# Seven products of the feed-forward summed in banks behind ScalarE copies, x rounded on ScalarE, output additions moved ahead of the sums of h

## The edit

x for the next batch is rounded on ScalarE in four parts, in the place where it added the bias to x1, and the bias is added after the first rounding of h. VectorE does the output additions `out(b - 1, 0)` and `out(b - 1, 1)` ahead of the first split and sum of h. The seven products come in another order, and three of them are added in PSUM onto sums that are already there: ScalarE copies the first product to a second bank (`copy_u1`) and the sum in that bank to a third (`copy_u2`), where the sums u2 and u3 on VectorE and three additions on GpSimd were. The sum terms of h have buffers of their own, banks and halves of queries are assigned anew, and the waits follow. Blank lines are left out of the diff.

```diff
--- before.py
+++ after.py
@@ -45,9 +45,12 @@
 W11, W12, W22, S1, S2, S3, S4 = range(7)
-PRODUCTS = [(W11, 0, 0, False), (S1, 1, 1, False), (S2, 2, 2, False), (S3, 3, 3, False),
-            (W12, 0, 0, True), (W22, 1, 3, True), (S4, 2, 1, True)]
+PRODUCTS = [(W11, 0, 0, False), (S1, 1, 1, False), (S2, 2, 2, True), (W12, 0, 0, True),
+            (S3, 3, 3, True), (S4, 2, 1, True), (W22, 1, 3, True)]
 PLACES = [0, 1, 3, 2, 0, 1, 2]
@@ -154,6 +157,9 @@
         def block_of(t, i, j):
             return t[:, 2 * i:2 * i + 2, HALVES[j]]
+        def queries_of(t, i, j):
+            return t[:, 2 * i:2 * i + 2, HALVES[1 - j]]
         def as_block(t):
             return t.rearrange("p (c q) -> p c q", c=2)
@@ -162,9 +168,8 @@
         w2_whole = [block_of(w2T, 0, 0), block_of(w2T, 1, 0), block_of(w2T, 1, 1)] + w2_sums
-        h_first, h_next = as_block(inv_sum[:, :]), block_of(hT, 0, 1)
-        h_whole = [block_of(hT, 0, 0), h_first, h_first, h_next, block_of(hT, 1, 0), block_of(hT, 0, 0), block_of(hT, 1, 1)]
-        u1, u2, u3 = as_block(probs[:, 2, :]), as_block(probs[:, 0, :]), as_block(probs[:, 1, :])
+        h_first, h_second, h_third = as_block(attnT[:, :]), as_block(inv_sum[:, :]), queries_of(hT, 0, 1)
+        h_whole = [queries_of(hT, 0, 0), h_first, h_second, h_third, queries_of(hT, 1, 0), queries_of(hT, 0, 0), queries_of(hT, 1, 1)]
         k_kept = nc.dram_tensor("k_kept", (BATCHES, 3, PROJ, KEYS), fp32, kind="Internal").ap()
@@ -190,10 +195,11 @@
         out_banks = [odds, late[1], late[0], odds]
-        wo_banks = [late[0], late[1], early[2], odds]
-        half_banks = [[late[0], evens, odds, late[1]], [early[2], early[0], early[3], early[1]]]
+        wo_banks = [early[2], early[3], late[1], odds]
+        down_banks = [early[0], early[1], late[1], late[0]]
+        half_banks = [[evens, odds, early[2], early[3]], [late[1], early[0], early[1], late[0]]]
         masks_loaded = sem("masks_loaded")
@@ -287,11 +293,9 @@
         h_late_split = sem("h_late_split")
         x1_biased = sem("x1_biased")
         corner_begun = sem("corner_begun")
+        side_begun = sem("side_begun")
         u1_copied = sem("u1_copied")
-        u2_done = sem("u2_done")
-        u3_done = sem("u3_done")
-        x2_begun = sem("x2_begun")
-        corner_done = sem("corner_done")
+        u2_copied = sem("u2_copied")
         down_mm = sem("down_mm")
         x2_done = sem("x2_done")
         late_score_mm = sem("late_score_mm")
@@ -510,8 +514,8 @@
             def split_x(n, p):
-                pool.wait_ge(x_rounded, n)
                 for c in range(CHUNKS):
+                    pool.wait_ge(x_rounded, CHUNKS * (n - 1) + c + 1)
                     nc.gpsimd.tensor_tensor(xT_lo[:, c, :], xT[p][:, c, :], xT_hi[:, c, :].bitcast(fp32), SUB).then_inc(x_split, 1)
                 pool.wait_ge(x_split, CHUNKS * n)
@@ -529,16 +533,7 @@
                     pool.wait_ge(h_summed, 3 * b + 3)
                     pool.wait_ge(h_split, 3 * b + 1)
-                    nc.gpsimd.tensor_tensor(block_of(hT, 0, 0), block_of(hT, 1, 0), h_next, SUB).then_inc(h_last_summed, 1)
-                def begin_x2(n, i, j):
-                    if n == 0:
-                        pool.wait_ge(u2_done, b + 1)
-                    nc.gpsimd.tensor_tensor(block_of(x2T, i, j), u2, block_of(x1T, i, j), ADD).then_inc(x2_begun, 1)
-                def finish_corner():
-                    pool.wait_ge(u3_done, b + 1)
-                    nc.gpsimd.tensor_tensor(block_of(x2T, 1, 1), block_of(x2T, 1, 1), u3, ADD).then_inc(corner_done, 1)
+                    nc.gpsimd.tensor_tensor(queries_of(hT, 0, 0), queries_of(hT, 1, 0), h_third, SUB).then_inc(h_last_summed, 1)
                 if not has_late:
                     for c in range(CHUNKS):
@@ -572,9 +567,6 @@
                     pool.wait_ge(keys_split, b + 1)
                     for n in range(4, 7):
                         split_late_h(n)
-                    begin_x2(0, 1, 0)
-                    begin_x2(1, 0, 1)
-                    finish_corner()
                 if has_early:
                     for c in range(CHUNKS):
                         pool.wait_ge(x1_rounded, CHUNKS * a + c + 1)
@@ -681,8 +673,22 @@
                     nc.scalar.copy(as_block(hT_hi[:, PLACES[n], :]), h_whole[n]).then_inc(h_rounded, 1)
                 def copy_u1():
                     act.wait_ge(down_mm, 7 * b + 1)
-                    nc.scalar.copy(u1, as_block(early[0][:, :])).then_inc(u1_copied, 1)
+                    nc.scalar.copy(down_banks[2][:, :], down_banks[0][:, :]).then_inc(u1_copied, 1)
+                def copy_u2():
+                    if has_next:
+                        act.wait_ge(q_rows_split, a + 1)
+                    if not first:
+                        act.wait_ge(out_done, CHUNKS * (b - 1) + 3)
+                    act.wait_ge(down_mm, 7 * b + 3)
+                    nc.scalar.copy(down_banks[3][:, :], down_banks[2][:, :]).then_inc(u2_copied, 1)
+                def round_x():
+                    act.wait_ge(x_loaded[p], 16 * (pair + 1 + p))
+                    for c in range(CHUNKS):
+                        nc.scalar.copy(xT_hi[:, c, :], xT[p][:, c, :]).then_inc(x_rounded, 1)
                 def bias_x1():
                     for c in range(CHUNKS):
@@ -770,14 +776,15 @@
                 relu(0)
                 if first:
                     round_w2(6)
-                bias_x1()
+                if has_next:
+                    round_x()
                 if not first:
                     round_late_probsT(b - 1)
                 if has_early:
                     copy_maxima()
                 relu(1)
                 round_h(0)
-                round_h(1)
+                bias_x1()
                 relu(2)
                 if has_early:
                     for i in range(4):
@@ -786,6 +793,7 @@
                 if has_early:
                     for i in range(4, HEADS):
                         exp(i)
+                round_h(1)
                 round_h(2)
                 if has_early:
                     part_evens()
@@ -796,8 +804,10 @@
                 if has_next:
                     round_q(a + 1, late[0])
                 copy_u1()
-                for n in range(4, 7):
-                    round_h(n)
+                round_h(4)
+                round_h(5)
+                copy_u2()
+                round_h(6)
                 if has_early:
                     round_attn(0)
                     round_attn(1)
@@ -866,7 +876,7 @@
                 def round_x():
                     dve.wait_ge(x_loaded[p], 16 * (pair + 1 + p))
-                    nc.vector.tensor_copy(xT_hi[:, :, :], xT[p][:, :, :]).then_inc(x_rounded, 1)
+                    nc.vector.tensor_copy(xT_hi[:, :, :], xT[p][:, :, :]).then_inc(x_rounded, CHUNKS)
                 def maxima(i):
                     t, half = i % TILES, i // TILES
@@ -883,14 +893,13 @@
                     if n == 0:
                         dve.wait_ge(h_done, CHUNKS * b + 2)
-                        nc.vector.tensor_tensor(h_first, h_next, block_of(hT, 0, 0), SUB).then_inc(h_summed, 1)
+                        nc.vector.tensor_tensor(h_first, h_third, queries_of(hT, 0, 0), SUB).then_inc(h_summed, 1)
                     elif n == 1:
                         dve.wait_ge(h_done, CHUNKS * b + CHUNKS)
-                        dve.wait_ge(h_split, 3 * b + 2)
-                        nc.vector.tensor_tensor(h_first, block_of(hT, 1, 1), h_next, SUB).then_inc(h_summed, 1)
+                        nc.vector.tensor_tensor(h_second, queries_of(hT, 1, 1), h_third, SUB).then_inc(h_summed, 1)
                     else:
                         dve.wait_ge(h_summed, 3 * b + 2)
-                        nc.vector.tensor_tensor(h_next, h_first, block_of(hT, 0, 0), ADD).then_inc(h_summed, 1)
+                        nc.vector.tensor_tensor(h_third, h_second, queries_of(hT, 0, 0), ADD).then_inc(h_summed, 1)
                 def split_h(n):
@@ -909,26 +918,22 @@
                         dve.wait_ge(group_v_kept[2], 32)
                     else:
                         dve.wait_ge(out_stored, 32 + 16 * CHUNKS * b)
-                    nc.vector.tensor_tensor(block_of(x2T, 1, 1), as_block(early[1][:, :]), block_of(x1T, 1, 1), ADD).then_inc(corner_begun, 1)
-                def sum_u2():
-                    dve.wait_ge(down_mm, 7 * b + 3)
-                    dve.wait_ge(u1_copied, b + 1)
-                    nc.vector.tensor_tensor(u2, as_block(early[2][:, :]), u1, ADD).then_inc(u2_done, 1)
-                def sum_u3():
-                    dve.wait_ge(down_mm, 7 * b + 4)
-                    dve.wait_ge(u2_done, b + 1)
-                    nc.vector.tensor_tensor(u3, as_block(early[3][:, :]), u2, ADD).then_inc(u3_done, 1)
+                    nc.vector.tensor_tensor(queries_of(x2T, 1, 1), as_block(down_banks[1][:, :]), queries_of(x1T, 1, 1), ADD).then_inc(corner_begun, 1)
+                def begin_side():
```

(68 more changed lines are left out.)

## The computation

```python
Qh, Kh, Vh = heads(Q @ W_q), heads(K @ W_k), heads(V @ W_v)     # Q = x, K = V = ctx
attn = softmax(einsum('bqhd,bkhd->bhqk', Qh, Kh) / sqrt(16))
ctx = einsum('bhqk,bkhd->bqhd', attn, Vh).reshape(b, lq, 128)
X = Q + ctx @ W_o
h = relu(X @ w1.T + b1)                 # w1, w2: 512 x 512
x = h @ w2.T + b2 + X
out = x + softmax(einsum('brd,bfd->brf', x, ctx_1024)) @ ctx_1024
```

## Baseline

| | before |
|---|---|
| median of 3 runs | 763.26 us (759.9 to 764.2) |
| profiled execution | 756.29 us, span 754.5 us |
| TensorE matmuls busy | 684.0 us (91%) |
| VectorE busy | 543.8 us (72%) |
| ScalarE busy | 370.9 us (49%) |
| GpSimd busy | 400.8 us (53%) |
| granted TensorE clock | 0.986 |
| chain that ended last | PE 51%, DVE 31%, issue 11%, ACT 2% |
| one step, 361.62 to 405.29 us | 43.67 us: PE 40.15, DVE 32.94, ACT 21.76, POOL 23.87 busy |
| load of x (1024 KB), issue to landing | 5.5 us median |

### One profiled run, no edit

One profiled execution on the slowest core, in us unless ns is written; L12 is line 12 of the kernel. 1 busy time (PEld: TensorE's weight loads), 2 busy tenths in 40 slices (PEclk: granted clock), 3 DMA queues, 4 the chain that ended last, 5 costly groups with the idle time before them and its releaser, 6 DMA issues.

```text
span 754.5 us, 12660 instructions
## 1 busy us (share of the span) xinstructions
PE 684.0 (91%) x4236; PEld 566.2 (75%) x4236; DVE 543.8 (72%) x759; ACT 370.9 (49%) x755; POOL 400.8 (53%) x302
## 2 busy tenths in 40 slices
PE   6998989989899898989989898998989899899887
PEld 5885877859678685967868587786858778687877
DVE  5674966768697775868778586877859677786754
ACT  5645454453545535354553535445354544537351
POOL 3758755457364654736365474536637553561724
PEclk9999999999999999999999999999999999999999
DMA  9793424324262442425234142523415252341011
GB/s 327 236 272 118 114 71 149 100 76 103 97 150 69 132 115 72 107 97 150 69 123 123 57 121 97 146 74 118 119 53 136 84 151 82 106 89 57 12 58 56
DMA packets 43216, 84.71 MB, mean 112 GB/s; under 512 B 11345, under 2 KB 23073, under 8 KB 39577
## 3 DMA queue, kind: packets, MB, share of 16 engines
q1 hardware_dynamic: 42761, 83.64, 38.1%
q10 hardware_dynamic: 432, 0.77, 0.3%
HBM read 50.96 MB, written 33.18 MB: 112 GB/s over the span
## 4 chain that ended last, share of the span: by engine, by line
PE 51%; DVE 31%; issue 11%; ACT 2%; POOL 1%; DMA 1%; DVEq 1%; SPq 0%; POOLq 0%
PE late L1098 9%; PE late L1100 8%; PE late L1099 8%; PE evens L1306 7%; DVE hT_lo L899 6%; DVE swapped_sum L968 4%; DVE attnT_lo L983 4%; DVE x2T L987 4%; PE early L1189 3%; PE odds L1233 2%; PE evens L1233 2%; DVE inv_sum L972 2%; PE early L1290 2%; PE early L1212 1%; DVE probs L917 1%
## 5 line engine op out<-in xcount | busy, mean ns | idle before, releaser
L515 POOL TENSOR_TENSOR xT_lo<-xT,xT_hi 128x512 fp32r<-128x512 f32 x60 | 92.9, 1577 | 122.5 <-DVE xT_hi L869 122.5
L1098 PE MATMUL late<-x1T_hi,w1T_hi 128*128 128x512 f32 x256 | 107.4, 420 | 33.1 <-DVE x2T L987 32.9
L1290 PE MATMUL early<-hT_hi,w_hi 128*128 128x256 f32 x448 | 128.0, 286 | 7.9 <-DVE probs L922 6.1
L1290 PE MATMUL early<-hT_lo,w_hi 128*128 128x256 f32 x448 | 126.7, 283 | 0.0
L1290 PE MATMUL early<-hT_hi,w_lo 128*128 128x256 f32 x448 | 126.6, 283 | 0.0
L581 POOL TENSOR_TENSOR x1T_lo<-x1T,x1T_hi 128x512 fp32r<-128x512 f32 x64 | 79.7, 1280 | 46.2 <-ACT x1T_hi L741 46.2
L1100 PE MATMUL late<-x1T_hi,w1T_lo 128*128 128x512 f32 x256 | 103.4, 404 | 0.0
L1099 PE MATMUL late<-x1T_lo,w1T_hi 128*128 128x512 f32 x256 | 103.4, 404 | 0.0
L1290 PEld LDWEIGHTS early<-hT_hi,w_hi 128*128 128x128 f32 x448 | 85.7, 191 | 10.6 <-issue 7.8
L1098 PEld LDWEIGHTS late<-x1T_hi,w1T_hi 128*128 128x128 f32 x256 | 50.4, 197 | 49.3 <-DVE x2T L987 39.7
L1290 PEld LDWEIGHTS early<-hT_lo,w_hi 128*128 128x128 f32 x448 | 85.8, 192 | 0.6
(11 more groups left out here) (211 smaller groups left out, 1543.6 us busy)
## 6 DMA issues: line engine op xcount, KB each, us to landing
outT_dram<-x2T SPq DMA_DIRECT2D x64, 256.0 KB, 2.1
xT<-xT_dram SPq DMA_DIRECT2D x15, 1024.0 KB, 5.5
q_stack<-q_kept SPq DMA_DIRECT2D x30, 384.0 KB, 5.8
q_kept<-wo SPq DMA_DIRECT2D x30, 256.0 KB, 2.3
late_keysT<-ctxT_dram SPq DMA_DIRECT2D x17, 240.0 KB, 2.6
q_kept<-wq SPq DMA_DIRECT2D x15, 256.0 KB, 2.8
keys<-ctx_dram SPq DMA_DIRECT2D x16, 240.0 KB, 6.5
k_stack<-k_kept SPq DMA_DIRECT2D x30, 90.0 KB, 2.4
```

The lines of the kernel that those rows point to most:

```text
L515: nc.gpsimd.tensor_tensor(xT_lo[:, c, :], xT[p][:, c, :], xT_hi[:, c, :].bitcast(fp32), SUB).then_inc(x_split, 1)
L1098: nc.tensor.matmul(out, w_hi, m_hi, start=first and n == 0, stop=False)
L1290: result = nc.tensor.matmul(out, w[:, factor, cols], h[:, place, rows], start=not adds and m == 0 and c == 0 and k == 0, stop=c == 1 and k ...
```

## On the chip

Faster: a run takes 7.7% less time than it did.

The kernel after takes 704.37 us (median of 4 runs, 703.53 to 707.36) against 763.73 us before (4 runs, 759.9 to 766.32): ratio 0.923, 95% interval 0.918 to 0.928.

What follows compares the result with a forecast made beforehand. TensorE was taken as the bound, busy 91% of the span. 2.35 - 0.3 - 0.2 left about 1.8 us per pass, times 14 is 26 us off 763.3: 737 us, with 8 chances in 10 for 726 to 754.

Steps and rivals of the forecast that it cites:

- The main cause: TensorE's wait ahead of the fourth product of w1 for two output additions on VectorE: 2.35 us per pass, nearly all removed.
- what stands ahead of them in VectorE's list: On VectorE ahead of the two output additions: rounding x (1.22 us) and two splits of h, the second 1.76 us.
- The second cause: TensorE's wait for the split attention, 0.8 us per pass, was expected to stay.
- no saving: Later on VectorE, two sums (0.69 us each) become one start of a block and one more final addition, gaining nothing.
- The costs: Per pass, 0.2 to 0.4 us for ScalarE's rounding of x and perhaps 0.3 us for a split of h on VectorE.
- other delays: On VectorE, the split of the second h term now stands ahead of the merge of the heads, perhaps 0.3 us.
- the rounding of x would hold up ReLU and the exps in every pass: Rival: ScalarE behind x's load delays these 2 us; with bank copies, 2.6 us per pass, near 768 us; slower: 0.05.

## Afterwards

### Why the prediction fell short: half the gain, outside the range

**The main cause was named, its price was too low.** The prediction held that TensorE waits 2.35 us per pass for two output additions which VectorE does too late, and that the new order removes this. With the order of the sums, splits and roundings of h alone taken from the change (x still rounded on VectorE, the old sums, the GpSimd additions kept), the kernel took 717.6 us instead of 761.5: 44 us of the 59. Its mean pass was 41.31 us instead of 44.44, 3.13 us less. About 2.3 us of it is the wait: the shortest passes of the kernel before, at full clock, took 43.6 us. Another 0.55 us is TensorE's clock. After the wait the granted clock was 0.50 for up to 2.73 us in five of 13 passes, 1.2 GHz instead of 2.4, and matmuls of 512 columns started 0.43 us apart instead of 0.23. The Trainium skill, page "TensorE: Matmul & The Clock Gate", section "Part 1: The HAM clock gate (the "warmup" mystery)", says that the array runs at 1.2 GHz after idling and at 2.4 GHz when it has been busy, and gives 426.7 ns between matmuls of 512 columns at the lower one; the trace agrees, with 0.43 us. The last 0.27 us stood in four other passes, at full clock, in which TensorE waited 1.1 us inside the seven products for a sum on VectorE. The prediction read one pass, and that one happened to be one of the four short ones. Two signs of it stood in the page and were passed over: a mean granted clock of 0.986, and timed runs of 760 to 764 us over a profiled one of 756 us. Later timed runs of the kernel before had mean clocks of 0.975 to 0.986, those of the kernel after 0.991 to 0.993.

**Why the additions were late.** The prediction put it down to what stands ahead of them in VectorE's list, the rounding of x and two splits of h. The order is one part of it, GpSimd the other: the two splits of h ahead of the additions took 1.79 and 1.76 us while GpSimd split x beside them, and the same operation took 0.68 us where GpSimd was idle. That is 2.2 us, nearly the whole wait. This is read from the traces; a kernel with the old order and GpSimd idle there was not tried.

**The second cause was judged the wrong way.** The prediction said that TensorE's wait of 0.8 us per pass for the split attention stays. It went. Three additions on GpSimd ran beside the two splits of the attention on VectorE, and a split took 1225 ns; the change removes these additions, and it took 479 ns. With only the three additions left out of the kernel before, a split took 485 ns and the wait was gone. With the order of h already in place, leaving them out moved the time from 717.6 to 698.9 us: 18.7 us, and the mean pass from 41.31 to 40.09 us, 1.22 us. The step that failed was to count operations on VectorE one for one at the durations of before, as "no saving", without asking what GpSimd's absence does to them. The Trainium skill, page "SBUF — State Buffer", section "Who interferes with whom", says that a VectorE instruction with two SBUF inputs contends with a GpSimd instruction that reads SBUF, and one with a single SBUF input does not; the runs agree on both: the splits (two SBUF inputs) went from 479 to 994 ns when GpSimd work was put back into the kernel after, and the additions beside them, with one input in a bank, kept 0.68 us.

**The costs were about right in size, not in place.** Half a microsecond per pass, 7 us in all, was taken off for ScalarE's rounding of x behind its load and for other delays. The kernel with the order of h and without the GpSimd additions took 698.9 us, the whole change 704.4: 5.4 us. But the passes of the two differ by 0.2 us only (40.09 and 40.30). Most of the cost comes once: in the profiled executions the first late scores begin at 92.47 us in the one and at 98.39 in the other. In the first pass of the change ScalarE waited 4.13 us for the load of x before it could round it and copy the row maxima, so TensorE waited 6.8 us for these, where it waited 1.7 in the other kernel, and the half clock followed. That the rounding of x would hold up ReLU and the exps in every pass did not come true: in the pass read ScalarE waited 2.0 us for x, and TensorE did not wait for exps.

**The sum.** 3.13 + 1.22 - 0.21 gives the 4.14 us per pass that were measured; the prediction had 2.35 - 0.5, 1.8 when rounded. Of the 2.3 us that it missed, 1.2 are the wait that went, 0.8 the clock and the second kind of pass, and 0.3 the costs per pass.

**What the gain hangs on.** The early output additions pay in full only together with the later rounding of the first sum of h. With the additions alone moved, the kernel took 745.9 us: ScalarE sat up to 4.6 us per pass ahead of that sum, with ReLU and the exps in line behind it, and TensorE waited 16.7 us for exps.

**What stays open.** How the bank sums would do without the rounding of x on ScalarE was not tried, so the 5.4 us are not divided between the two by a run; the trace puts most of them at the load of x in the first pass. The kernel of 698.9 us leaves work out, so it is a bound and not a version that could be used.

### What to carry to other kernels

Price a wait of TensorE over several passes, not one: the wait itself, and the half clock that may follow it. Read the clock of each pass, as a longer pass need not be one at half clock. When work leaves GpSimd, look for VectorE operations with two SBUF inputs that ran beside it, and price them anew from the same shape where GpSimd is idle. Look at the first pass by itself: there the load of x cost TensorE 6.8 us, and in no later pass over 0.7. Before an operation is moved within one engine, follow which in-order engine waits for what it overtakes; an early addition was worth 15 us alone and 44 us with the roundings moved to match.

### What was not expected of the hardware

- The clock fell behind a wait of 2.47 us in five of 13 passes and not in the others, with the same wait: 1.00 in the pass that began at 361.62, 0.50 for 2.73 us in the next.
- A kernel with less work had a lower clock: without the GpSimd additions but with the wait for the output additions, the mean granted clock of the profiled run was 0.968, against 0.986 before.
- GpSimd pays too: splitting x (two SBUF inputs, 128x512) took 1577 ns before, when VectorE worked beside it, and 1300 ns after. Two operations that both began at 389.67 took 1.84 us on GpSimd and 0.68 on VectorE; where GpSimd began 0.02 us ahead, at 478.34, they took 1.30 and 1.83.
